# One Householder step rewritten: pair instructions on VectorE, one more small product on TensorE, shorter filler runs

## The diff under test

The names in the diff are semaphores and tiles of one column (128x1), if nothing else is said. The next column is made from x times (mask / mu) instead of (mask x) times (1 / beta), with a factor 1/h in both. u and Au are made by one VectorE instruction of two elements for each partition, and so are their products with 1/h; GpSimd's instruction for Au is gone. `wcol`, the column that multiplies u's row in the update, is now made right behind the row product, and the second half of the update of A stands ahead of the reciprocal of mu instead of behind `beta`. The correction of the product with `A1` comes from a new matmul on TensorE, the column times `wcol`, instead of two more columns of the first matmul. The filler at "x" is 512 columns shorter and that at "q" 256.

```diff
@@ vector, update @@
-                rows = rows_of(n)
-                prow = rows[1][:, n:P]
+                along_u, along_au = (row[:, n:P] for row in rows_of(n))
                 v.wait_ge(prow_ready, n + 1)
-                nc.vector.scalar_tensor_tensor(dot[:, :], prow[:, 1:2], beta[:, :], s_[:, :], ALU.mult, ALU.add).then_inc(by_dve, 1)
                 link.sync()
-                nc.vector.scalar_tensor_tensor(A1[:, n:P], prow, utcol[:, :], A[:, n:P], ALU.mult, ALU.subtract).then_inc(half_ready, 1)
+                link.mark(nc.vector.scalar_tensor_tensor(dot[:, :], along_au[:, 1:2], beta[:, :], s_[:, :], ALU.mult, ALU.add))
+                nc.vector.scalar_tensor_tensor(A1[:, n:P], along_au, utcol, A[:, n:P], ALU.mult, ALU.subtract).then_inc(half_ready, 1)
                 middle()
-                v.wait_ge(by_pool, 4 * n + AU)
-                v.wait_ge(by_dve, dot_of(n))
-                link(nc.vector.scalar_tensor_tensor(wc0[:, :], utcol[:, :], dot[:, :], X3[:, n + 1, 3:4], ALU.mult, ALU.subtract))
-                link.mark(nc.vector.tensor_tensor(wcol[:, :], wc0[:, :], tau[:, n:n + 1], ALU.mult))
-
-            def update_rest(n):
-
-                nc.vector.scalar_tensor_tensor(A[:, n:P], rows_of(n)[0][:, n:P], wcol[:, :], A1[:, n:P], ALU.mult, ALU.subtract).then_inc(a_ready, 1)
+                link.sync()
+                link(nc.vector.tensor_tensor(rho[:, :], dot[:, :], tau[:, n:n + 1], ALU.mult))
+                nc.vector.scalar_tensor_tensor(wcol[:, :], utcol, rho[:, :], tau_au, ALU.mult, ALU.subtract).then_inc(wcol_ready, 1)
+                v.wait_ge(half_ready, n + 2)
+                v.wait_ge(wcol_ready, n + 2)
+                nc.vector.scalar_tensor_tensor(A[:, n:P], along_u, wcol[:, :], A1[:, n:P], ALU.mult, ALU.subtract).then_inc(a_ready, 1)
@@ vector, reflect @@
                 v.wait_ge(mu_ready, n + 1)
-                link.mark(nc.vector.reciprocal(rmu[:, :], mu[:, :]))
-                v.wait_ge(by_pool, 4 * n + RHO)
-                link.mark(nc.vector.scalar_tensor_tensor(took[:, :], rho[:, :], before_u, before_au, ALU.mult, ALU.subtract))
+                nc.vector.reciprocal(rmu[:, :], mu[:, :]).then_inc(rmu_ready, 1)
+                link.mark(nc.vector.tensor_scalar(sg[:, :], alpha, 0.0, -0.5, ALU.is_ge, ALU.add))
+                v.wait_ge(rmu_ready, n + 1)
+                link.mark(nc.vector.scalar_tensor_tensor(mu2[:, :], rmu[:, :], sigma, mu[:, :], ALU.mult, ALU.add))
+                link.sync(1)
+                link.mark(nc.vector.tensor_tensor(half_alpha[:, :], sg[:, :], alpha, ALU.mult))
                 v.wait_ge(wx_ready, n + 1)
-                link.mark(nc.vector.tensor_scalar(sg[:, :], alpha, 0.0, -0.5, ALU.is_ge, ALU.add))
-                link.sync(2)
-                link.mark(nc.vector.scalar_tensor_tensor(mu2[:, :], rmu[:, :], sigma, mu[:, :], ALU.mult, ALU.add))
-
-                link.sync(2)
-                nc.vector.scalar_tensor_tensor(wx[:, :], utcol[:, :], took[:, :], pC[:, 0:1], ALU.mult, ALU.subtract).then_inc(wx_kept, 1)
-                link.sync()
+                nc.vector.scalar_tensor_tensor(wx, X3[:, n, 2:3], from_wcol, from_half, ALU.mult, ALU.subtract).then_inc(wx_kept, 1)
+                link.sync(1)
                 link.mark(nc.vector.tensor_tensor(beta[:, :], mu2[:, :], sg[:, :], ALU.mult))
-                if n:
-                    link.sync(1)
-                    update_rest(n - 1)
-                link.sync()
-                nc.vector.reciprocal(rb[:, :], beta[:, :]).then_inc(by_dve, 1)
-
-
-                link.mark(nc.vector.scalar_tensor_tensor(h[:, :], beta[:, :], alpha, sigma, ALU.mult, ALU.add))
-                nc.vector.scalar_tensor_tensor(u, e1, beta[:, :], xm, ALU.mult, ALU.add).then_inc(u_ready, 1)
+                link.sync(1)
+                link.mark(nc.vector.scalar_tensor_tensor(h[:, :], mu2[:, :], half_alpha[:, :], sigma, ALU.mult, ALU.add))
+
+                v.wait_ge(wx_kept, n + 1)
+                v.wait_ge(a_ready, n + 1)
+                link.sync(1)
+                nc.vector.scalar_tensor_tensor(X3[:, n + 1, 2:4], IAQ[:, n + 1:n + 2 + P:P], beta[:, :], X3[:, n, 0:4:3], ALU.mult, ALU.add).then_inc(u_ready, 1)
                 link.sync()
                 link.mark(nc.vector.reciprocal(hinv, h[:, :]))
-                v.wait_ge(by_dve, rb_of(n))
-                link.mark(nc.vector.tensor_tensor(rbh[:, :], xl[:, :], rb[:, :], ALU.mult))
-
+                v.wait_ge(below_made, gm_of(n))
+                link.sync()
+                link.mark(nc.vector.scalar_tensor_tensor(xh[:, :], xm, hinv, gm[:, :], ALU.mult, ALU.mult))
                 v.wait_ge(along_ready, n + 1)
                 link.mark(nc.vector.scalar_tensor_tensor(s_[:, :], beta[:, :], along_1, along_x, ALU.mult, ALU.add))
+                v.wait_ge(u_ready, n + 1)
+                link.mark(nc.vector.tensor_tensor(scaled_[:, :], X3[:, n + 1, 2:4], hinv.broadcast_to([P, 2]), ALU.mult))
+                v.wait_ge(below_made, wxm_of(n))
                 link.sync(1)
-                link.mark(nc.vector.tensor_tensor(xh[:, :], rbh[:, :], hinv, ALU.mult))
-                v.wait_ge(by_pool, 4 * n + PART)
-                link.mark(nc.vector.tensor_tensor(utcol[:, :], u, hinv, ALU.mult))
-                link.sync(1)
-
                 nc.vector.scalar_tensor_tensor(X3[:, n + 1, 0:1], xh[:, :], s_[:, :], wxm[:, :], ALU.mult, ALU.subtract).then_inc(x_ready, 1)
@@ gpsimd, reflect @@
-                pool.wait_ge(x_ready, n + 1)
-                masked = nc.gpsimd.tensor_tensor(xl[:, :], X3[:, n, 0:1], LT[:, n + 1:n + 2], ALU.mult)
-                if n:
-                    pool.wait_ge(by_dve, dot_of(n - 1))
-                    masked = nc.gpsimd.tensor_tensor(rho[:, :], dot[:, :], tau[:, n - 1:n], ALU.mult)
-                masked.then_inc(by_pool, 1)
                 sort_edges(turn, r)
                 background(turn, r)
-
+                pool.wait_ge(rmu_ready, n + 1)
+                nc.gpsimd.tensor_tensor(gm[:, :], rmu[:, :], LT[:, n + 1:n + 2], ALU.mult).then_inc(below_made, 1)
+                pool.wait_ge(below_made, gm_of(n))
                 pool.wait_ge(wx_kept, n + 1)
-                nc.gpsimd.tensor_tensor(wxl[:, :], wx[:, :], LT[:, n + 1:n + 2], ALU.mult).then_inc(by_pool, 1)
-                pool.wait_ge(by_pool, 4 * n + BELOW)
-                pool.wait_ge(by_dve, rb_of(n))
-                nc.gpsimd.tensor_scalar(wxm[:, :], wxl[:, :], rb[:, :], floor[:, n + 2:n + 3], ALU.mult, ALU.subtract).then_inc(by_pool, 1)
-                nc.gpsimd.tensor_scalar(X3[:, n + 1, 3:4], A[:, n + 1:n + 2], beta[:, :], wx[:, :], ALU.mult, ALU.add).then_inc(by_pool, 1)
+                nc.gpsimd.tensor_scalar(wxm[:, :], X3[:, n, 3:4], gm[:, :], floor[:, n + 2:n + 3], ALU.mult, ALU.subtract).then_inc(below_made, 1)
@@ tensor, reflect @@
-            FILL_X, GROWTH, FILL_Q, FILL_ROWS = 1792, 5, 512, 256
+            FILL_X, GROWTH, FILL_Q, FILL_ROWS = 1280, 5, 256, 256
...
-                if n:
-                    t.wait_ge(by_pool, 4 * (n - 1) + AU)
                 t.wait_ge(x_ready, n + 1)
...
-                nc.tensor.matmul(pS[:, 0:4], xm.broadcast_to([P, P]), X3[:, n, :], start=True, stop=True).then_inc(sums_ready, 1)
+                nc.tensor.matmul(pS[:, 0:2], xm.broadcast_to([P, P]), X3[:, n, 0:2], start=True, stop=True).then_inc(sums_ready, 1)
                 t.wait_ge(half_ready, n + 1)
-                nc.tensor.matmul(pC[:, 0:1], A1[:, :], xm, start=True, stop=True).then_inc(wx_ready, 1)
+                nc.tensor.matmul(pC[:, 0:1], A1[:, :], xm, start=True, stop=True)
+                t.wait_ge(wcol_ready, n + 1)
+                nc.tensor.matmul(pC[:, 1:2], xm.broadcast_to([P, P]), wcol[:, :], start=True, stop=True).then_inc(wx_ready, 1)
                 edges(turn, r, "x")
                 background(turn, r, "x")
                 beside = X_Q[r] if all(k is not None for k in pairs_of(turn)[1:]) else (0, 0)
                 keep_clock(nc, pQ, ident, FILL_X + GROWTH * n - 4 * P * beside[0])
 
                 t.wait_ge(wx_kept, n + 1)
-                nc.tensor.matmul(pC[:, 1:3], wx[:, :].broadcast_to([P, P]), X3[:, n, 0:2], start=True, stop=True).then_inc(along_ready, 1)
+                nc.tensor.matmul(pC[:, 2:4], X3[:, n, 3:4].broadcast_to([P, P]), X3[:, n, 0:2], start=True, stop=True).then_inc(along_ready, 1)
```

More of the change, by code:

```diff
@@ L254, in eigenvectors @@
     floor = sb("floor", [P, P])
-    mu, rmu, mu2, sg, beta, rb, h, s_, dot, wc0, wcol, wx, xl, wxl, rbh, xh, wxm, rho, took, utcol = (
-        sb(n, [P, 1]) for n in ("mu", "rmu", "mu2", "sg", "beta", "rb", "h", "along", "dot", "wc0", "wcol", "wx", "xl", "wxl", "rbh", "xh", "wxm", "spread", "took", "utcol"))
+    mu, rmu, mu2, sg, half_alpha, beta, h, s_, dot, wcol, gm, xh, wxm, rho = (
+        sb(n, [P, 1]) for n in ("mu", "rmu", "mu2", "sg", "half_alpha", "beta", "h", "along", "dot", "wcol", "gm", "xh", "wxm", "rho"))
+    scaled_ = sb("scaled", [P, 2])
```

(23 more changed lines are left out.)

## The computation

```python
h = relu(layernorm(x)); x = x + L0(h, adj)   # graph convolution, two batch norms
h = relu(layernorm(x)); x = x + L1(h, adj)   # edge attention, segment softmax
h = relu(layernorm(x)); x = x + L2(h, adj)   # spectral layer, below
h = relu(layernorm(x)); x = x + L3(h, adj)   # graph convolutions, four LSTMs

def L2(features, A, W1, b1, W2, b2):
    deg = sum(A, 0) + sum(A, 1) - diagonal(A)
    s = where(deg > 0, rsqrt(deg), 0)
    _, U = eigh(s[:, None] * (diag(deg) - A) * s[None, :])
    agg = einsum('mn,bnd->bmd', U.T, features)
    return einsum('nm,bmd->bnd', U, relu(agg @ W1 + b1) @ W2 + b2)
```

## Where the time went without the edit

| | before |
|---|---|
| median of 3 runs | 763.89 us (763.75 to 764.22) |
| the profiled execution, its own time | 764.07 us |
| span of its slowest core | 762.4 us |
| TensorE busy | 627.1 us (82%), 3745 matmuls |
| VectorE busy | 609.8 us (80%), 3681 instructions |
| ScalarE busy | 490.5 us (64%) |
| GpSimd busy | 245.8 us (32%) |
| granted TensorE clock, mean, die 0 / die 1 | 0.910 / 0.914 |
| stretch 30 to 360 us: TensorE / VectorE / GpSimd busy | 314.8 / 303.8 / 194.5 us |
| stretch 30 to 360 us: granted TensorE clock | 1.00 in every 30 us |
| stretch 30 to 360 us: reflector steps that end in it | 121 |

### Profiler output for the unedited kernel

The page is one execution under the profiler, slowest core; times in us unless marked ns, Lnnn a source line. Parts: engine busy times, 40 slices in busy tenths (PEclk is TensorE's granted clock), DMA queues, the critical chain, the costliest instruction groups (busy, mean ns, idle before and its releaser), DMA issues. The chain is left out here.

```text
span 762.4 us, 14593 instructions; the slowest of 8 cores (760.2 to 762.4 us)
## 1 busy us (share of the span) xinstructions
PE 627.1 (82%) x3745; PEld 468.5 (61%) x3745; DVE 609.8 (80%) x3681; ACT 490.5 (64%) x1553; POOL 245.8 (32%) x905
## 2 busy tenths in 40 slices
PE   5899999999999999999488798686391677679886
PEld 4677777777777777888244443332370564557886
DVE  4989899999999999999899799978646545347775
ACT  1135788888888888887458679677351135465663
POOL 3656665555555555555400000000210530000000
PEclk9999999999999999999779889779596778899997
DMA  2690000000000000000000000000300001110001
GB/s 46 176 279 6 2 2 2 2 2 1 2 2 2 3 2 2 2 2 1 2 0 1 1 1 1 0 1 1 111 2 5 2 0 29 28 56 0 1 1 56
DMA packets 11458, 15.90 MB, mean 21 GB/s; under 512 B 2349, under 2 KB 6254, under 8 KB 11118
## 3 DMA queue, kind: packets, MB, share of 16 engines
q1 hardware_dynamic: 11374, 14.95, 7.3%
HBM read 12.79 MB, written 2.16 MB: 20 GB/s over the span
## 5 line engine op out<-in xcount | busy, mean ns | idle before, releaser
L142 PE MATMUL eig_pQ<-IAQ 128*128 128x256 bf16 x731 | 124.3, 272 | 0.5 <-PEq L160 0.5
L719 PE MATMUL eig_pD<-big,L_W 128*128 128x256 f32 (+1 forms) x306 | 90.9, 379 | 0.0
L647 ACT ACTIVATE eig_mu<-eig_pS,tiny 128x1 f32<-128x1 f32 x126 | 33.0, 262 | 80.2 <-PE eig_pS L778 77.8
L142 PEld LDWEIGHTS eig_pQ<-IAQ 128*128 128x128 bf16 x731 | 75.0, 105 | 14.6 <-issue 0.7
L981 DVE SCALAR_TENSOR_TENSOR eig_prod<-eig_shifts,eig_d,eig_R 128x64 f32<-128x64 f32 x256 | 61.0, 277 | 0.3
L988 DVE SCALAR_TENSOR_TENSOR eig_R<-eig_R,eig_ne,eig_prod 128x64 f32<-128x64 f32 x256 | 60.6, 277 | 0.0
L778 PEld LDWEIGHTS eig_pS<-eig_X 128*128 128x128 f32 x252 | 37.4, 187 | 36.3 <-POOL eig_X L549 34.8
L795 PE MATMUL eig_pP<-IAQ,eig_X 128*128 128x256 f32 (+62 forms) x252 | 57.0, 307 | 1.3
L548 POOL TENSOR_SCALAR eig_wxm<-eig_wxl,eig_rb,eig_floor 128x1 f32<-128x1 f32 x126 | 47.1, 374 | 28.2 <-DVE eig_rb L393 25.4
L780 PE MATMUL eig_pC<-eig_X,eig_A 128*128 128x1 f32 x252 | 47.9, 259 | 7.8 <-DVE eig_A L350 5.1
L581 ACT ACTIVATE eig_hb<-x,eig_b_b,eig_b_r 128x128 f32<-128x128 f32 x128 | 52.4, 483 | 0.5 <-POOL eig_b_b L456 0.5
(11 more groups left out here) (565 smaller groups left out, 1939.3 us busy)
## 6 DMA issues: line engine op xcount, KB each, us to landing
x<-in_Wih SPq DMA_DIRECT2D x1, 1024.0 KB, 7.0
x<-in_Whh SPq DMA_DIRECT2D x1, 1024.0 KB, 8.6
rest<-x SPq DMA_DIRECT2D x16, 64.0 KB, 2.4
x<-rest SPq DMA_DIRECT2D x1, 1024.0 KB, 5.8
out<-x SPq DMA_DIRECT2D x4, 256.0 KB, 2.5
L_W<-in_L_W SPq DMA_DIRECT2D x2, 128.0 KB
srow_i<-in_srow_i SPq DMA_DIRECT2D x1, 128.0 KB
x<-in_x SPq DMA_DIRECT2D x8, 0.5 KB, 10.4
```

The costliest lines, as they stand in the source:

```text
L142: nc.tensor.matmul(bank[:, 0:FILL], bits[:, 0:P], bits[:, 0:FILL], start=True, stop=True)
L719: last = nc.tensor.matmul(pD[j][:, first * P:(first + count) * P], T["L0_W1"][:, j * P:(j + 1) * P], big[:, bass.ds(of_pair(k, l) + first ...
```

## On the chip

Run time went up by 25.0%.

| | before | after |
|---|---|---|
| median, timed on one chip | 763.82 us (10 runs) | 954.17 us (952.32 to 959.82, 10 runs) |
| ratio to before | | 1.2497 (95% interval 1.2474 to 1.2520) |
| span of the profiled execution's slowest core | 762.4 us | 958.1 us |
| mean granted TensorE clock, cores | 0.907 to 0.920 | 0.661 to 0.683 |
| last new column (end of the reflector steps) | 365.0 us | 559.8 us |

The kernel became 25% slower. The last new column comes 194.8 us later, and the spans differ by 195.7 us: all of it is in the reflector stretch. Ratios are taken without runs in which one die ran over 1% longer than the other at a lower clock, and that leaves out one run of the last experiment (809.15 us) and all four of the old step with the shorter filler, which therefore has no ratio.

What follows compares the result with a forecast made beforehand. The prediction took TensorE's and VectorE's chains as nearly equally long in the 126 reflector steps. TensorE's longer chain was to add 0.03 us over 105 steps, about 3 us, nothing in the first 21: 767 us, range 750 to 777.

Steps and rivals of the forecast that it cites:

- Two fillers fewer give 0.22 us back to TensorE's chain: TensorE, reflector steps: two fillers fewer save 0.22 us, as three took 0.33; nothing more saved at "q" with background blocks there.
- The new product puts the background 0.32 us later: TensorE, reflector steps: the product needs wcol and stands ahead of the background, which starts at 101.89 instead of 101.57.
- Net, u comes 0.05 to 0.2 us sooner on VectorE: VectorE, reflector steps: u about 0.35 us sooner behind the reciprocal of mu, the reciprocal 0.16 later; net 0.05 to 0.2 sooner.
- Nothing in the first 21 steps: First 21 of the 126 reflector steps: no time added, the extra cost counted only over the other 105.
- its own terms, 0.10 us with two blocks and 0.04 with one: Net loss per reflector step, by background blocks at "q": 0.10 us with two, about 0.04 with one.
- The rival, 749 us: Reflector steps: fillers and background were waiting room, VectorE's chain sets the step, 0.12 us saved in each of 126; faster: 0.36.
- nothing behind the reflector steps changes: After the reflector stretch, which ends at about 360 us: no change expected.

Runs made afterwards that it cites:

- the last experiment: New step with the filler of before, second half of the update of A moved back behind beta: 800.38 us (4 runs), ratio 1.0454 to the kernel before.

## Looking back

### Why the prediction was wrong

The kernel took 954.17 us, 25% more than the 763.82 before. The main cause is TensorE's clock: the shorter filler took away two of the three to five bf16 filler matmuls of 256 columns behind the first background place, and in the reflector steps the granted clock then stayed at or near 0.50 instead of 1.00. With nothing but the filler put back, the new step (the rest of the change) took 802.42 us; so 152 of the 190 us are the clock's, and 38 stay with the new step, some 34 of them at full clock. With the filler put back at the first place alone it took 806.56 us, at the second place alone 946.15. With the filler of the old step shortened and nothing else, that kernel took 863.36 us.

- *"Two fillers fewer give 0.22 us back to TensorE's chain"* is the step that failed. The fillers were priced as time alone. A core with the old step and the short filler took 2.67 us for a step with one background block at the second place (a block is 128 columns of the first layer's work, and a step has none, one or two there) while it was at full clock, against 2.68 before, and 2.70 against 2.74 for one with two blocks. The fillers stood in time that TensorE had to wait anyway: with them gone, its weight load for the sums along the product stood idle for VectorE's `wx` 45 times in 140 us, and once before. What they held up was the clock. In the changed kernel, with the clock near 0.50, a step took 4.2 us with one block and 4.6 with two, where the same steps with the long filler took 2.8 and 3.1: the two background blocks 1.00 us instead of 0.52, a filler 0.21 instead of 0.11. The profile before had both signs, fillers whose result nobody reads and a clock of 1.00 in every row of the stretch, and the sum had no term for it; its range, 750 to 777 us, could not hold what followed.
- *The clock.* Long stretches of the traces read 0.50 or 1.00, and the kernel that lost filler fell to the lower one. The Trainium skill, "TensorE: Matmul & The Clock Gate", Part 1: The HAM clock gate, says that a hardware monitor sets the clock by how busy the engine has been and shows two states, 1.2 and 2.4 GHz. By that rule the cut in filler could cost the clock, and the trace agrees with the two levels. The profile's busy share does not tell them apart: 98 to 99% busy went with 0.50 from 200 to 500 us, and 95 to 96% with 1.00 before.
- *Why it stays low* is shown only in part. With the short filler, the old step ran at full clock in 31 to 90 of its 125 steps, depending on the core, the new step in 7 to 11: 863 against 954 us. So the new step makes the loss worse. Whether that is the added wait for wcol or the smaller matmuls was not tried apart.
- *"The new product puts the background 0.32 us later"* was right: 1.07 us after dot, the first instruction behind the row product, instead of 0.74, measured at full clock with the long filler. It was worth less than that: with the product left out the kernel took 789.80 us instead of 802.42, and at full clock its 125 steps 371.9 us instead of 381.3, so 9 us. Steps with one block hardly moved (2.92 instead of 2.93 us).
- *"Net, u comes 0.05 to 0.2 us sooner on VectorE"* failed as well. At full clock it came 0.14 later, at 1.91 us after dot instead of 1.77. The reciprocal of mu slipped by 0.31 us, not 0.16; between it and u 0.17 us were saved, not 0.35; and the leg from u to the new column, which the forecast did not price, grew from 0.64 to 0.87 us. Twenty instructions became eighteen. But in the leg from u to the new column xh now starts 0.10 us behind the recorded end of the instruction ahead, whose result it reads, and the new column 0.03 us behind. Before, five of the six starts in that leg lay 0.08 us ahead of the neighbour's end, and one 0.01 behind. These gaps make 0.30 us more, the shorter instructions 0.05 less, which is the growth of the leg. It is the clearest part of the 25 us that stay without the new product; the rest was not taken apart. Moving the second half of the update back behind beta, as before, gave 5 us (376.6 us for the 125 steps).
- *"Nothing in the first 21 steps"* failed too: at full clock, with the long filler, the first 20 took 3.34 us each at the median instead of 2.99. For the other 105 steps the forecast took 3 us where its own terms, 0.10 us with two blocks and 0.04 with one, make about 7; they cost 29.
- *The rival, 749 us*, said that the fillers were waiting room and that a shorter chain on VectorE would give 0.12 us a step. Its first half was right in time, not in clock; its second fell with the shortening of that chain: even at full clock and without the new product, the new step's 125 steps took 25 us more than the old one's.
- That nothing behind the reflector steps changes was right: the last new column moved by 194.8 us and the span by 195.7.

### What to carry to other kernels

Matmuls whose result nobody reads can be there to hold the clock: before they are cut, or a wait is put ahead of them, ask what each stretch costs at 1.2 GHz, and give that case a chance and a price of its own, here a step of 4.2 us instead of 2.8. Read the granted clock first in every profile, and do not take a busy share of 98% for health: count matmuls in a stretch, or take the length of one known matmul. On a chain of 128x1 instructions look at which of them wait for their neighbour, and not at their number alone: here eighteen took longer than twenty. Where one core sets the time and its clock can dip, compare cores at full clock: the medians gave 13 us and 2 us for two edits that were worth 9 and 5.

### What the runs showed that was not expected

- A busy TensorE did not bring the clock back: shown 98 to 99% busy from 200 to 500 us, it had a mean clock of 0.51 to 0.55 there on all eight cores.
- In the kernel before, too, a core can fall to half clock where the reflector steps begin (0.59 from 20 to 28 us on core 7), and comes back by 28 us. The long filler did not keep it from falling there.
- With the new step and the long filler the clock still dipped on some cores, and at the same steps on different cores: 9 to 12 on two of them, 103 to 105 on a third. With the filler at the first place alone, two cores dipped from step 103 to 107 or 108. What is special about these steps was not looked into.
- The cores go their own ways when the clock is nearly lost: with the old step and the short filler they spanned 784.5 to 871.0 us while doing the same work.
- A VectorE instruction that waits for the one right ahead of it started 0.10 us after that one's recorded end (wcol to the update, the reciprocal of h to xh) or 0.04 us (rho to wcol); neighbours that do not wait for each other overlapped by 0.08 us. The two with 0.10 us wait for two semaphores, the one with 0.04 for one. Whether that makes the difference was not tried.
